# First batch's expert steps: token weights spread by transfers and applied on GpSimd, fp32 down product, two gate banks

## What was changed

Only the first batch's expert steps change their way of working. Their token weights are turned in float32, stored chunk by chunk to a scratch in DRAM (`shares`), and loaded from there with a broadcast over 128 partitions, one 128x512 tile a step, three held (`wb`, in the memory of `gp`). GpSimd multiplies the hidden product by this tile (`weigh`). The activation goes in float32 straight into one float32 down matmul; nothing is split. The gate product alternates between banks 3 and 5, the second of which held the spread weight. The down weights are loaded once in float32; the float16 halves that the second batch still uses are made at the end of its attention by ScalarE and VectorE. The selector matrix, its setup on GpSimd, the split of the weights into three bfloat16 parts and the matmul that spread them go. The diff, cut to its core:

```diff
-WEIGHTS_AT = {8: 2, 17: 3, 30: 4, 34: 5}
+WEIGHTS_AT = {8: 2, 17: 3}
...
-HALVES = ((0, 6), (6, 12))
-COMB_AT = {SLOTS - 2 + n: n for n in range(len(HALVES))}
+COMB_AT = {SLOTS - CH + 1 + n: n for n in range(CH - 1)}
+HELD_WEIGHTS = 3
+DOWN_HIGH_AT = CHUNKS_BEFORE[BLK] + 3
+DOWN_LOW_AT = DOWN_HIGH_AT + 1
...
+    shares = nc.dram_tensor("shares", (E, N), F32, kind="Internal").ap()
...
-        wg = sb("wg", [P, 2, EX, P], F16); wu = sb("wu", [P, 2, EX, P], F16); wd = sb("wd", [P, 2, EX, P], F16)
+        wg = sb("wg", [P, 2, EX, P], F16); wu = sb("wu", [P, 2, EX, P], F16); wd = sb("wd", [P, EX, P])
...
-        selw = sb("selw", [3 * E, E, P], BF16)
...
+        wd_high, wd_low = (row[:, k, 0:EX * P // 2].bitcast(F16).rearrange("p (e d) -> p e d", e=EX) for k in (1, 2))
...
-        cpart = sb("cpart", [P, BLK, 3, E], BF16); combT = sb("combT", [3 * E, N], BF16)
+        combT = sb("combT", [E, 2, W])
...
+        wb = gp[:, :, :, :].rearrange("p r h t -> p r (h t)").bitcast(F32)
...
-            return bank[3 if smooth(s) else (3, 2)[s % 2]]
+            return bank[((3, 5) if smooth(s) else (3, 2))[s % 2]]
...
+                if n == 2:
+                    sp.dma_start(wd[:, 0:E, :], down_w.rearrange("e f d -> f e d")).then_inc(wd_loaded, 16)
+                    sp.dma_start(wd[:, E:EX, :], sh_down_w.rearrange("(s f) d -> f s d", s=NS)).then_inc(wd_loaded, 16)
...
-            with sp.Fori(0, NB * CH) as it:
-                sp.wait_ge(out_ready, it + 1)
-                sp.dma_start(batch_view(out)[:, bass.ds(it * PER, PER), :],
-                             x[:, bass.ds(it * PER, PER), :]).then_inc(stored, 16)
+            def store_shares(c):
+                sp.wait_ge(comb_copied, c + 1)
+                sp.dma_start(shares[:, c * W:(c + 1) * W], combT[:, c % 2, :]).then_inc(comb_stored[c], 16)
+            def store_result(f):
+                sp.wait_ge(out_ready, f + 1)
+                sp.dma_start(batch_view(out)[:, f * PER:(f + 1) * PER, :],
+                             x[:, f * PER:(f + 1) * PER, :]).then_inc(stored, 16)
+            for c in range(CH - 1):
+                store_shares(c)
+            for c in range(CH):
+                sp.wait_ge(comb_stored[c], 16)
+                for e in range(E):
+                    n = E * c + e
+                    if c == 1 and e == 0:
+                        store_shares(CH - 1)
+                    if c and e == E // 2:
+                        store_result(c - 1)
+                    if n >= HELD_WEIGHTS:
+                        sp.wait_ge(silu_weighted, n - HELD_WEIGHTS + 1)
+                    sp.dma_start(wb[:, n % HELD_WEIGHTS, :],
+                                 shares[e:e + 1, c * W:(c + 1) * W].broadcast_to([P, W]))\
+                      .then_inc(weight_loaded[n % HELD_WEIGHTS], 16)
+            for f in range(CH - 1, NB * CH):
+                store_result(f)
...
-            chain.step(pool.memset(selw[:, :, :], 0.0))
...
-            for k in range(3):
-                chain.settle()
-                chain.step(pool.affine_select(out=selw[:, :, :], in_=selw[:, :, :], compare_op=ALU.not_equal,
-                                              fill=G_UP / (H_UP * W_UP) ** 2 / 2, base=-E * k, pattern=[[-1, E], [0, P]],
-                                              channel_multiplier=1))
...
-                w, dst = stage[:, n % 2, :, :], (wg, wu, wd)[n // 2]
+                w, dst = stage[:, n % 2, :, :], (wg, wu)[n // 2]
...
+            def weigh(s):
+                e = s % EX
+                n = E * (s // EX) + e
+                if e >= E:
+                    return
+                pool.wait_ge(hidden_ready, s + 1)
+                pool.wait_ge(weight_loaded[n % HELD_WEIGHTS], 16 * (n // HELD_WEIGHTS + 1))
+                if s >= 2:
+                    pool.wait_ge(act_ready, s - 1)
+                pool.tensor_tensor(sw[:, s % 2, :], hid[:, s % 2, :], wb[:, n % HELD_WEIGHTS, :], ALU.mult)\
+                    .then_inc(silu_weighted, 1)
             def step(s):
-                if s < NB * STEPS:
-                    pool.wait_ge(act_high, s + 1)
-                    if s >= HELD:
+                if s == 0:
+                    weigh(0)
+                if smooth(s + 1):
+                    weigh(s + 1)
+                n = s - (NB - 1) * STEPS
+                if 0 <= n < STEPS:
+                    pool.wait_ge(act_high, n + 1)
+                    if n >= HELD:
                         pool.wait_ge(down_made, s - HELD + 1)
-                    pool.tensor_tensor(gp[:, s % HELD, 1, :], act_g[:, s % 2, :], gp[:, s % HELD, 0, :], ALU.subtract)\
+                    pool.tensor_tensor(gp[:, n % HELD, 1, :], act_g[:, s % 2, :], gp[:, n % HELD, 0, :], ALU.subtract)\
                         .then_inc(act_split, 1)
...
+                if n == DOWN_HIGH_AT and b + 1 == NB:
+                    act.wait_ge(probs_turned, NCH * b + CHUNKS_BEFORE[BLK - 1])
+                    act.wait_ge(wd_loaded, 32)
+                    act.mul(wd_high, wd[:, :, :], W_UP).then_inc(wd_high_ready, 1)
...
-                    act.wait_ge(act_ready, s - 1)
+                    if smooth(s - 2):
+                        act.wait_ge(hidden_ready, s - 1)
+                    else:
+                        act.wait_ge(act_ready, s - 1)
...
-                if 1 <= s <= NB * STEPS:
+                n = s - 1 - (NB - 1) * STEPS
+                if 0 <= n < STEPS:
                     act.wait_ge(act_ready, s)
-                    if s > HELD:
+                    if n >= HELD:
                         act.wait_ge(down_made, s - HELD)
-                    act.copy(gp[:, (s - 1) % HELD, 0, :], act_g[:, (s - 1) % 2, :]).then_inc(act_high, 1)
+                    else:
+                        act.wait_ge(silu_weighted, E * CH)
+                    act.copy(gp[:, n % HELD, 0, :], act_g[:, (s - 1) % 2, :]).then_inc(act_high, 1)
...
-            def turn_weights(lot, dst):
-                for i in range(*lot):
-                    last = pe.transpose(dst[0:3 * E, :].bitcast(BF16)[:, (i - lot[0]) * P:(i - lot[0] + 1) * P],
-                                        cpart[:, i, :, :], identb[:, :])
+            def turn_weights(c, dst):
+                for k in range(PER):
+                    last = pe.transpose(dst[0:E, k * P:(k + 1) * P], comb[:, c * PER + k, :], ident[:, :])
                 last.then_inc(comb_turned, 1)
...
-                    pe.wait_ge(stage_used, 6)
+                    pe.wait_ge(stage_used, 4)
+                    pe.wait_ge(wd_loaded, 32)
...
                     if e == 0 and c in (0, CH - 1):
                         pe.wait_ge(mix_split, CH * (s // STEPS) + (CH if c else CH - 1))
-                    if s and smooth(s - 1):
-                        pe.wait_ge(hidden_ready, s)
-                    elif s and smooth(s - 2):
+                    if s == (NB - 1) * STEPS + 1:
                         pe.wait_ge(turned_copied, NB * NCH)
-                    elif s:
+                    elif s >= 2 and smooth(s - 2):
+                        pe.wait_ge(hidden_ready, s - 1)
+                    elif s >= 2:
                         pe.wait_ge(silu_ready, s - 1)
                     pair(gate_bank(s)[:, :], [wg[:, h, e, :] for h in range(2)],
...
-                if smooth(s) and e < E:
-                    if e == 0 and c in (0, CH - 1):
-                        pe.wait_ge(comb_copied, 3 if c else 2)
-                    if E * (s // EX) + e:
-                        pe.wait_ge(silu_weighted, E * (s // EX) + e)
-                    mm(bank[5][:, :], selw[:, e, :], combT[:, c * W:(c + 1) * W], start=True, stop=True)\
-                        .then_inc(weight_made, 1)
...
                 def up():
                     if s and smooth(s - 1):
                         pe.wait_ge(act_ready, s)
                     elif s and smooth(s - 2):
-                        pe.wait_ge(silu_weighted, E * (s // EX))
+                        pe.wait_ge(hidden_ready, s - 1)
                     elif s:
                         pe.wait_ge(act_ready, s - 1)
                     pair(up_bank(s)[:, :], [wu[:, h, e, :] for h in range(2)], data).then_inc(up_made, 1)
...
                 if s >= 2 and smooth(s - 2):
                     d = s - 2
-                    pe.wait_ge(act_split, d + 1)
+                    pe.wait_ge(act_ready, d + 1)
                     if d % EX == 0 and d:
                         pe.wait_ge(out_scaled, d // EX)
-                    pair(bank[6][:, :], [wd[:, h, d % EX, :] for h in range(2)],
-                         [gp[:, d % HELD, h, :] for h in range(2)], start=(d % EX == 0), stop=(d % EX == EX - 1))\
-                        .then_inc(down_made, 1)
+                    mm(bank[6][:, :], wd[:, d % EX, :], act_g[:, d % 2, :], start=(d % EX == 0),
+                       stop=(d % EX == EX - 1)).then_inc(down_made, 1)
...
-                                    [gp[:, d % HELD, h, k * P:(k + 1) * P] for h in range(2)],
```

(105 more changed lines are left out.)

## The computation

```python
h = layernorm(x) * (1 + ca) + sa                      # x: (2, 2048, 128) float32
x = x + ga * attention(h)                             # causal attention with a distance threshold
h = layernorm(x) * (1 + cb) + sb
x = x + gb * experts(h)

def experts(x):                                       # E = 16 routed and 2 shared experts, D = F = 128
    topk_idx, tw = route(x)                           # 4 experts of 16 for each token
    combine = (one_hot(topk_idx, E) * tw[..., None]).sum(1)
    h = einsum('td,edf->etf', x, gate_w)
    u = einsum('td,edf->etf', x, up_w)
    y = einsum('etf,efd->etd', silu(h) * u, down_w)
    routed = einsum('etd,te->td', y, combine)
    return routed + silu(x @ sh_gate_w) * (x @ sh_up_w) @ sh_down_w
```

## The kernel as it stood

| what | value |
|---|---|
| time, median of 3 runs (lowest to highest) | 697.61 us (695.02 to 699.42) |
| the profiled execution: its time, its span | 696.7 us, 695.0 us |
| TensorE matmuls busy | 584.5 us (84%) |
| VectorE busy | 558.8 us (80%) |
| ScalarE busy | 397.0 us (57%) |
| GpSimd busy | 384.8 us (55%) |
| first batch's expert steps, from the first weight multiply to the last | 208.4 to 519.6 us |

### One profiled run, no edit

The page is one execution under the profiler, slowest core; times in us unless marked ns, Lnnn a source line. Parts: engine busy times, 40 slices in busy tenths (PEclk is TensorE's granted clock), DMA queues, the critical chain, the costliest instruction groups (busy, mean ns, idle before and its releaser), DMA issues. The chain is left out here.

```text
span 695.0 us, 11540 instructions
## 1 busy us (share of the span) xinstructions
PE 584.5 (84%) x3660; PEld 336.3 (48%) x3660; DVE 558.8 (80%) x1519; ACT 397.0 (57%) x793; POOL 384.8 (55%) x343
## 2 busy tenths in 40 slices
PE   1765878887678898898989999799788789999995
PEld 1644445555452443344445455355444455656563
DVE  3478899997879798767877786767995999898887
ACT  0522666787434844557786878766346345555552
POOL 8359455938504242679777567734224345555564
PEclk9997789999978999999999999999999999999999
DMA  6201001100000000000000000000000000000000
GB/s 189 73 1 34 1 0 35 35 0 1 1 1 0 1 0 1 17 1 1 0 1 17 0 2 1 1 17 0 1 1 16 1 1 16 1 17 1 2 16 17
DMA packets 14052, 9.14 MB, mean 13 GB/s; under 512 B 1556, under 2 KB 12840, under 8 KB 13992
## 3 DMA queue, kind: packets, MB, share of 16 engines
q1 hardware_dynamic: 13992, 8.41, 4.2%
HBM read 6.31 MB, written 2.10 MB: 12 GB/s over the span
## 5 line engine op out<-in xcount | busy, mean ns | idle before, releaser
L547 POOL TENSOR_TENSOR gp<-stage,gp 128x512 f16<-128x512 f32 x144 | 167.2, 1161 | 216.8 <-ACT gp L703 204.9
L703 ACT CAST gp<-stage 128x512 f16<-128x512 f32 x144 | 88.3, 613 | 74.3 <-DVE stage L1485 73.0
L690 ACT ACTIVATE stage<-bank 128x512 f32<-128x512 f32 x144 | 84.7, 588 | 29.5 <-PE bank L748 29.2
L652 ACT COPY ptr<-bank 128x512 f32<-128x512 f32 (+2 forms) x80 | 41.5, 518 | 65.9 <-PE bank L880 65.2
L895 PE MATMUL bank<-v,ptr 128*128 128x128 f32 x544 | 77.5, 284 | 1.9 <-DVE x L1258 1.9
L1409 DVE SCALAR_TENSOR_TENSOR hid<-stage,bank 128x512 f32<-128x512 f32 x72 | 49.1, 682 | 31.2 <-ACT stage L690 31.2
L895 PEld LDWEIGHTS bank<-v,ptr 128*128 128x128 f32 x544 | 71.4, 201 | 4.1 <-ACT ptr L652 1.6
L1467 DVE SCALAR_TENSOR_TENSOR ysb<-bank,comb,ysb 128x128 f32<-128x128 f32 x240 | 67.1, 343 | 0.1
L746 PE MATMUL bank<-h,wg 128*128 128x512 f16 x144 | 56.2, 391 | 11.6 <-DVE hid L1409 11.3
L1485 DVE SCALAR_TENSOR_TENSOR stage<-bank,stage 128x512 f32<-128x512 f32 x72 | 49.7, 690 | 16.3 <-ACT stage L690 14.2
L746 PE MATMUL bank<-wd,gp 128*128 128x128 f16 x288 | 52.3, 220 | 12.5 <-DVE ysb L1467 9.0
(11 more groups left out here) (269 smaller groups left out, 1393.3 us busy)
## 6 DMA issues: line engine op xcount, KB each, us to landing
out_x<-x SPq DMA_DIRECT2D x8, 256.0 KB, 2.3
stage<-in_L_ffn_gate_w SPq DMA_DIRECT2D x1, 576.0 KB, 7.4
stage<-in_L_ffn_up_w SPq DMA_DIRECT2D x1, 576.0 KB, 4.3
stage<-in_L_ffn_down_w SPq DMA_DIRECT2D x1, 576.0 KB, 4.3
stage<-in_L_ffn_gate_w SPq DMA_DIRECT2D x1, 448.0 KB, 7.1
stage<-in_L_ffn_up_w SPq DMA_DIRECT2D x1, 448.0 KB, 3.6
stage<-in_L_ffn_down_w SPq DMA_DIRECT2D x1, 448.0 KB, 3.6
row<-in_L_wmod SPq DMA_DIRECT2D x1, 384.0 KB
```

What stands on the lines that cost most here:

```text
L547: pool.tensor_tensor(gp[:, s % HELD, 1, :], act_g[:, s % 2, :], gp[:, s % HELD, 0, :], ALU.subtract)\
L690: act.activation(sg[:, s % 2, :], gate_bank(s)[:, :], func, scale=half_of / (H_UP * W_UP))\
L703: act.copy(gp[:, (s - 1) % HELD, 0, :], act_g[:, (s - 1) % 2, :]).then_inc(act_high, 1)
```

## Timing with the edit

New time over old: 0.9563, so faster.

The changed kernel takes 666.87 us (664.28 to 667.33) against 696.85 of the kernel before: ratio 0.9563, 95% interval 0.9525 to 0.9602.

The account below looks back on a forecast made before the run. TensorE bounds the longer 170 us stretch and alternates with VectorE in the first 107 us; savings 24, 18, 4 and 3 less 3 sum to 46, rounded up to 48: 697.6 - 48 = 650 us, range 634 to 668.

Parts of the forecast that it names:

- the price of the float32 down product: In batch 0's 72 expert steps: two passes, 0.43 us, instead of 0.66 in three fp16 passes, saving TensorE 15 us.
- The steps' saving: First batch's expert steps: 24 us saved in the 107 us stretch, 18 in the 170, 4 in the routing-bound 37.
- the time ahead of them: Before the expert steps: dropping five small operations that split the weights, and the shorter setup, give 3 us.
- the late split: Splitting the down weights late, on ScalarE then VectorE, costs 3 us together with the scratch's first round trip.
- VectorE's 44 us: In the expert steps VectorE loses 64 multiplies of 0.69 us, 44 us; not all the relief pays.
- GpSimd's multiply: In the expert steps: replaces a subtraction of the same size (1.16 us), expected hidden; 0.25 us more per step gives 716 us.
- The second gate bank: In the expert steps: two banks end TensorE's wait for the hidden product; sum 46 rounded up to 48 for them.
- The scratch's round trip: The scratch's first round trip costs 3 us together with splitting the down weights late.

## Afterwards

### Why the prediction held only at the edge of its range, and which step of it failed

The forecast was 650 us, range 634 to 668. The kernel takes 666.9, just inside the upper end, and gains 30 us where 48 were forecast.

**The main cause of the gain** is TensorE's time in the first batch's expert steps: the matmul that spread the token weights is gone, an estimated 18 us of the steps. With such a matmul put back (and one gate bank, which alone changed nothing: 664.6 us) the kernel took 688.2 us, and its steps 323.8 us, as long as before the change. Two smaller parts go with it. VectorE no longer multiplies by the weight: with that multiply back on VectorE the kernel took 676.9 us, 10 more, of which an estimated half is the multiply's own price. And GpSimd does less work before the steps begin: with that work put back, unread, it took 672.9 us, 6 more.

**The step that failed is the price of the float32 down product.** The forecast took it as two passes, 0.43 us, cheaper than three float16 passes (0.66 us), and so counted 15 us of TensorE's time as saved. It costs 0.86 us, so TensorE pays some 14 us more instead (72 x 0.20). The Trainium skill, FP8 and Floating Point Precision, "TensorE Precision Notes", says that true float32 takes four passes through the array; the traces agree, 0.86 us against 0.215 from start to start for one float16 pass of the same shape. The row that the forecast's price was read from was the second of two records that the profile writes for one such matmul; the first lay ahead of the chosen stretch. The count of the group gave it away, 32 records where the code issues 16 products:

```profile
L785 PE MATMUL bank<-hT,wT 128*128 128x512 f32 x32 | 21.2, 756 | 14.1 <-DVE kT L1225 12.4 <-DVE qT L1225 1.7
```

With two passes in its place the kernel took 651.1 us, with three 657.9, with the four of float32 666.9. So at about the price that the forecast had assumed (0.46 us measured for two passes), the kernel takes about what was forecast, 650 us. That the two agree so closely is partly luck, as the next paragraph shows.

**The steps' saving was also sized too large, and the time ahead of them too small, and these two hide each other.** With two passes the steps got 36.5 us shorter (324.2 to 287.7), where 46 had been counted in the stretches of the steps, before 3 us for the late split and the round trip. The forecast let as much reach the end as it took from TensorE (41 us) and more. Measured, 29 us taken from TensorE's down products gave 14.4, and 33 us added by a matmul like the old spread (64 x 0.52) cost 22.3. Ahead of the steps, 3 us had been counted, and 8.9 came.

**VectorE and GpSimd.** The forecast held that not all of VectorE's 44 us would pay, and that was right. With the multiply back on VectorE the steps got 11.0 us longer, but 5.6 of these came from seven small VectorE operations that ran beside GpSimd's in that run and took 7.1 us, against 1.5 after the change and 2.4 before it; that leaves about 5. GpSimd's multiply was expected to be hidden, and mostly it is: VectorE waited for it 10.6 us, in 7 places. It was not hidden between 299 and 326 us of the trace, where the chain of waits runs through GpSimd's queue with this multiply as its largest share, 30.7%.

**The second gate bank** was given 2 us. It is worth nothing that is measured: 664.6 us with one, 666.9 with two.

**The scratch's round trip** had been put at 3 us with the late split of the down weights. The chain after the change shows the first weight transfer with 4.3 us on the path at the start of the steps. From the first tanh to the first activation pass 6.6 us, against 4.8 before the change, so the round trip costs an estimated 1.8. What the late split costs was not measured by itself.

**How it adds up in the steps.** The spread's matmul an estimated -18 us (22.3 measured with a copy of it that costs 0.52 us instead of 0.43), the multiply's move off VectorE an estimated -5, the float32 product instead of three passes +7.6, the gate bank 0: about -16, against -22.1 measured. The parts were measured one at a time around different kernels. The missing 6 us stay open. The split of the activation on ScalarE and GpSimd, which is also gone, was not put back by itself; part of them may be its share, but that is not shown. With the whole 11 us for the multiply the sum would come to -21 and seem to close, by luck.

### What to carry to other kernels

Price a matmul from start to start, over all the records that it leaves: compare the count of the group with the number of instructions that the code issues, and let the timeline begin well ahead of the instruction that is priced. A float32 matmul here cost four float16 passes, so three passes over float16 halves are cheaper for TensorE; float32 pays only where the splitting costs more than that pass, and what the splitting cost here was not measured. Before the time that a put-back operation costs is called its price, look where in the trace it was lost: with the token weight's multiply put back on VectorE, half of the 11 us that the steps lost were lost in one place, to other operations. And look at what a change takes from an idle-looking engine ahead of the first dependent work: there GpSimd's "free" work was worth 8.5 us of the trace, 6.0 of the median.

### What the runs showed of the hardware

A short VectorE operation beside a long one of GpSimd can last until that one ends. Before the change, GpSimd's first two operations on the weights and two 128x2 operations of VectorE end together, at 20.8 and at 23.0 us, to within 0.1 us; operations that read from a bank, between them, are short:

```profile
18.73 2.10 POOL L461 TENSOR_TENSOR wg<-stage,w_up 128x1152 f16<-128x1152 f32 x1 [1.87 <-DMA stage<-in_L_ffn_gate_w]
20.91 2.10 POOL L462 TENSOR_TENSOR stage<-stage,w_up 128x1152 f32<-128x1152 f32 x1
...
18.95 1.91 DVE L1066 TENSOR_SCALAR colu<-cols 128x2 f32<-128x2 f32 x1
...
21.12 0.15 DVE L1070 COPY md<-bank 128x12 f32<-128x12 f32 x1
21.31 1.73 DVE L1072 TENSOR_SCALAR md<-md 128x2 f32<-128x2 f32 x1
```

After the change the constants are ready earlier, VectorE passes these two ahead of GpSimd's operations, and they take 0.16 and 0.17 us:

```profile
17.61 0.16 DVE L1116 TENSOR_SCALAR colu<-cols 128x2 f32<-128x2 f32 x1
...
18.21 0.17 DVE L1122 TENSOR_SCALAR md<-md 128x2 f32<-128x2 f32 x1
```

So 1.4 us earlier constants became 4.7 us at the first normalization (23.3 to 18.6 us). With GpSimd's early work put back these two took 1.53 and 1.73 us again, and the first normalization started at 22.9. The Trainium skill, SBUF — State Buffer, "Who interferes with whom", says that the two engines share a pair of ports, that of two instructions which need it the one that issues first holds it until it ends, and that the other is blocked; these rows agree.

The weights' 256 KB transfers, 3.1 us from issue to landing in the median, ran beside the steps at a DMA share of 0.20; GpSimd waited for them 4.6 us in the whole kernel, in two places.
